# Graph attention with expert feed-forward: loads, score halves, parameters and split units rearranged

## The chip, the cores and the metric

The kernel runs on the 8 cores of one Trainium2 chip, each core on its own 128 of the 1024 nodes (for all 8 batches). The metric is device microseconds of the slowest core.

## What is computed

For every batch b of 8, with x of 1024 nodes by 128 features, adj a 0/1 matrix of 1024 by 1024:

```python
h = einsum('bnd,od->bno', layernorm(x), W)
e = (h @ a_left)[:, :, None] + (h @ a_right)[:, None, :]
e = where(e > 0, e, 0.2 * e); e = where(adj == 0, -1e9, e)
x = x + einsum('bij,bjd->bid', softmax(e), h)            # attention
n = layernorm(x)
w = softmax(mean(n, axis=0) @ Wr + br)                   # a weight per node and expert
h = relu(bn1(einsum('bfd,edh->bfeh', n, W1) + b1))
h = relu(bn2(einsum('bfeh,ehk->bfek', h, W2) + b2))
y = einsum('bfeh,ehd->bfed', h, Wo) + bo                 # 8 experts
x = x + einsum('bfed,fe->bfd', y, w)
```

All data are float32 but adj, which is int32. bn is a batch norm with given mean, variance, scale and shift.

## The kernel before

There is one block with an instruction stream written out by hand for each engine, and semaphores between them. Nothing is reordered by a planner: each engine works in the order of its code, and a wait holds back all that stands behind it on that engine.

**Attention** goes over the batches b = 0..7. SyncE issues all loads on one queue (L292 to L326): features `x_t` in X_SLOTS = 5 slots of 512 KB, `adj_t` in 3 slots of 512 KB, all parameters in `small`, and `w_raw` (W1, W2, Wo, 1.5 MB in one transfer). `load_x(b)` for b of 5 and more waits until batch b - 5 has been used three times: by `r_raw`, `xs` and by the residual. `load_adj(b)` waits for the mask of b - 3. VectorE computes statistics of the features (`batch_stats`, L640), a product with a vector for each of 8 tiles (`node_sums`, `dot`, L646), `own_sum`, `scores` (L680), the residual (L690), the statistics of the result, and `tokens_lo` (L720). GpSimd makes reciprocal roots (`rstd`, a power, L358), `r_kept`, `l_col` and the scaled features `xs` (L380). TensorE, in `row_scores(b)`, spreads `r_kept` over rows with 8 transposes (L890) and adds the mask with 2 matmuls (L896) into two PSUM banks named `rb`; ScalarE's `rising(b)` (called slope below, L473) reads all 1024 columns at once, `scores(b)` follows on VectorE, `exponentials(b)` (exp, L482) on ScalarE, then `transpose_probs`, two copies `probsT`, and `attend(b)` (16 matmuls, L923), `copy_attT` and `project(b)` (L931). In step s of the loop TensorE runs rows(s+1), project(s-1), transposes(s), attend(s); ScalarE runs exp(s), attT(s-1), slope(s+1), two copies, mask(s+2).

**The handover.** The weights are rounded to fp32r (`w1_hi` on ScalarE) with a remainder (`w1_lo`, `weights_lo`, L391 on GpSimd). On GpSimd there stand ahead of `weights_lo(0)` five instructions for the first layer's batch norm parameters (L426 to L434).

**Feed-forward** has 16 units k (expert k % 8, half k // 8 of the 1024 tokens). TensorE's loop over ticks runs `layer1(tick)` (3 matmuls of 512 columns, L973 to L975), `layer3(k)` for the units due in this tick (two of them in ticks 7 to 10), and `layer2(tick-1)`. A layer 2 unit is one fp32 matmul (L990, two records in the trace), but for the units in SPLIT2 = 9, 10, 12, 13 it is three fp32r matmuls (L995 to L998) of a rounded `a1_hi` (ScalarE, `round_a1`) and a remainder `a1_lo` (VectorE, `remainder1`, L754). VectorE's `gate(k)` (L740) makes `a2_g`, in G_SLOTS = 3 slots, from the second layer's result; `round_gated` (ScalarE) and `remainder2` (VectorE, L762) split it for layer 3, and `y_psum` counts layer 3 units and frees the slots. Shift and routing steps stand in ticks 9 and 11, `output(0)` (L786) behind gate(11).

**The start.** SyncE loads half of batch 0's features (256 KB), then `small` (117 KB), then the other half. VectorE takes the statistics of the first half, then those of W, and forms `Wc` (L796); GpSimd makes the second layer's scales `bn_s` from `small` (L399 to L403), which TensorE spreads (L1039) before rows(0).

Of the kernel before, what the change touches and what calls it, by code (L numbers as in the profile page):

```python
# [26 lines left out]
X_SLOTS = 5  # L27
XS_SLOTS = 3
G_SLOTS = 3
# [3 lines left out]
def gat_moe(nc, x_pairs, adj, smalls, weights, out):  # L33
# [14 lines left out]
    with ctx:  # L48
# [11 lines left out]
        small = sb("small", [P, smalls.shape[1]])  # L60
# [23 lines left out]
        x_t = sb("x_t", [P, X_SLOTS, TP * D * 2])  # L84
# [44 lines left out]
        a2 = sb("a2", [P, EARLY, HALF])  # L129
# [20 lines left out]
        small_loaded = sem("small_loaded")  # L150
        x_loaded = [sem(f"x_loaded{i}") for i in range(X_SLOTS)]
        x_first_loaded = sem("x_first_loaded")
        adj_loaded = [sem(f"adj_loaded{i}") for i in range(ADJ_SLOTS)]
        w_loaded = sem("w_loaded")
# [122 lines left out]
        SPLIT2 = [9, 10, 12, 13]  # L277
        W2_PARTS = [slice(P, 3 * P), slice(4 * P, 6 * P)]
# [5 lines left out]
        def w2_part(e):  # L284
            return 1 if e < 3 else 2
# [7 lines left out]
        def _(sp):  # L293
# [14 lines left out]
            for i, part in enumerate((x_first_loaded, x_loaded[0])):  # L308
                pairs = slice(i * TP // 2, (i + 1) * TP // 2)
                sp.dma_start(x_t[:, 0].rearrange("p (t n) -> p t n", t=TP)[:, pairs],  # L310
                             x_pairs[0, :, pairs].rearrange("p t d e -> p t (d e)")).then_inc(part, 16)
                if i == 0:
                    sp.dma_start(small[:], smalls).then_inc(small_loaded, 16)
# [23 lines left out]
        def _(pool):  # L337
# [22 lines left out]
            def node_scores(b):  # L360
# [3 lines left out]
                if b >= 2:  # L364
                    pool.wait_ge(rb_psum, b - 1)
                tt(r_kept[:, b % 2], r_raw[:, b % 2], n_rstd[:, b % 3], ALU.mult).then_inc(r_ready, 1)

            def own_score(b):

                pool.wait_ge(lw_ready, b + 1)  # L370
                if b >= 2:
                    pool.wait_ge(relu_ready, b - 1)
# [15 lines left out]

            def weights_lo(part):
# [8 lines left out]
            pool.wait_ge(small_loaded, 16)  # L398
# [7 lines left out]
            tt(bn_t[:, E:], pair[2][:, E:], pair[3][:, E:], ALU.subtract).then_inc(bn_step, 1)  # L406
            pool.wait_ge(bn_step, 3)
            pool.wait_ge(s2_ready, 1)
            tt(bn_t[:, E:], bn_t[:, E:], bn_s[:, E:], ALU.mult).then_inc(bn_step, 1)
            pool.wait_ge(bn_step, 4)  # L410
# [44 lines left out]
        def _(act):  # L455
# [3 lines left out]
            def non_edges(b):  # L459

                act.wait_ge(adj_loaded[b % ADJ_SLOTS], 16 * (b // ADJ_SLOTS + 1))
                if b >= 2:
                    act.wait_ge(rb_psum, b - 1)
# [142 lines left out]
            for tick in range(6, UNITS):  # L606
# [9 lines left out]
                if tick == 9:  # L616
                    round_a1(9)
# [542 lines left out]
```

## Time and profile before

| | before |
|---|---|
| median of 2 timed runs | 105.72 us (105.26 to 106.19) |
| profiled execution | 103.43 us |
| its span, slowest core (core 1) | 101.6 us |
| spans of the 8 cores | 98.4 to 101.6 us |
| busy in core 1: TensorE, VectorE, ScalarE, GpSimd | 87.9, 72.5, 70.8, 51.9 us |
| adj loads, issue to landing, median | 9.1 us |
| whole feature loads, issue to landing, median | 7.6 us |

Times in the profile are microseconds from the first instruction of the core's span. Busy times are sums of recorded lengths; neighbours on ScalarE and VectorE overlap by up to a tenth of a microsecond in the records, so an engine can be full at a little below its stretch. L numbers are lines of the kernel before.

### The profile page before, as it was taken

Reading aid. Unit: us, or ns where it says so; the run is one execution under the profiler, and the core shown is the slowest. Engines: PE = TensorE matmul, PEld = TensorE weight load, DVE = VectorE, ACT = ScalarE, POOL = GpSimd, SP = SyncE. Lnnn points to the kernel's source line nnn. Section 1 sums busy time; section 2 is a strip of 40 time slices with the busy share of each in tenths; the row PEclk is TensorE's granted clock in tenths of the full one; section 3 lists DMA queues with packets and bytes.
Section 4 is the critical chain, followed back from the end, with each engine's and each line's share of the span. In section 5 each row is a group of like instructions: output and inputs, shape, how many; then the busy total and the mean of one; then the engine's idle time right before and its main releaser. Section 6 shows DMA issues by size and latency. Waiting matters only on the chain.

```text
span 101.6 us, 1797 instructions; the slowest of 8 cores (98.4 to 101.6 us)
## 1 busy us (share of the span) xinstructions
PE 87.9 (87%) x517; PEld 71.6 (70%) x517; DVE 72.5 (71%) x281; ACT 70.8 (70%) x120; POOL 51.9 (51%) x74
## 2 busy tenths in 40 slices
PE   3629996697979897999975999999999999998980
PEld 3429976596979795979765896767566687686660
DVE  0087979999999919999181973253689887699670
ACT  5004667979797789789995668889856885685500
POOL 4069397998878854979999887730000000000000
PEclk9999999999999999999999999999999999999999
DMA  1988999900979999200000000000000000002003
GB/s 17 213 266 279 348 277 316 371 27 6 289 208 273 361 314 324 105 0 0 0 0 0 6 0 0 0 0 0 0 0 0 6 0 0 0 0 106 0 0 103
DMA packets 3177, 10.71 MB, mean 105 GB/s; under 512 B 352, under 2 KB 736, under 8 KB 3040
## 3 DMA queue, kind: packets, MB, share of 16 engines
q1 hardware_dynamic: 3168, 10.61, 33.7%
q8 instruction: 4, 0.07, 0.3%
q14 instruction: 5, 0.04, 0.2%
HBM read 10.08 MB, written 0.52 MB: 104 GB/s over the span
## 4 chain that ended last, share of the span: by engine, by line
PE 55%; DVE 14%; DMA 14%; POOL 7%; ACT 4%; issue 2%; DVEq 0%; SPq 0%; POOLq 0%
DMA x_t<-x_pairs 14%; PE bank L990 9%; PE bank L923 6%; PE bank L890 4%; PE bank L973 4%; POOL xs L380 4%; DVE n_stats L640 3%; PE bank L974 3%; PE bank L975 3%; ACT slope_part L473 3%; DVE y_out L646 3%; PE bank L1009 3%; PE bank L1012 3%; PE bank L1010 3%; DVE score L680 2%
## 5 line engine op out<-in xcount | busy, mean ns | idle before, releaser
L923 PE MATMUL bank<-probsT,xs 128*128 128x128 f32 x128 | 16.1, 279 | 2.9 <-ACT probsT L457 2.8
L923 PEld LDWEIGHTS bank<-probsT,xs 128*128 128x128 f32 x128 | 15.0, 192 | 3.8 <-issue 3.7
L640 DVE BATCH_NORM_STATS2 n_stats<-x_t 128x6 f32<-128x256 f32 x32 | 11.6, 412 | 7.6 <-DMA x_t<-x_pairs 7.6
L380 POOL TENSOR_TENSOR xs<-x_t,n_rstd 128x1024 f32<-128x1024 f32 x8 | 15.2, 1904 | 0.2 <-issue 0.2
L513 ACT ACTIVATE a<-bank,bn_t,bn_s 128x512 f32<-128x512 f32 x16 | 12.4, 773 | 4.1 <-PE bank L975 4.1
L646 DVE CUSTOM_DVE_ANT_0 y_out<-x_t,wr_b 128x128 f32<-128x128 f32 x64 | 14.6, 283 | 0.5 <-ACT wr_b L549 0.5
L358 POOL TENSOR_TENSOR n_rstd<-n_var,minus_half 128x8 f32<-128x8 f32 x8 | 14.1, 1767 | 0.7
L473 ACT ACTIVATE slope_part<-bank,l_col 128x1024 f32<-128x1024 f32 x8 | 8.9, 1117 | 3.9 <-PE bank L896 3.9
L990 PE MATMUL bank<-a,w_raw 128*128 128x512 f32 x22 | 11.3, 596 | 0.0
L457 ACT ACTIVATE a_hi<-a_g 128x512 fp32r<-128x512 f32 x12 | 7.5, 628 | 4.6 <-DVE a_g L740 4.6
L973 PE MATMUL bank<-xT_hi,w_hi 128*128 128x512 f32 x16 | 9.3, 581 | 1.1 <-POOL w_lo L391 1.1
L680 DVE CUSTOM_DVE_ANT_0 score<-bank,slope_part 128x1024 f32<-128x1024 f32 x8 | 9.7, 1215 | 0.6 <-ACT slope_part L473 0.6
L464 ACT ACTIVATE mask<-adj_t,big 128x1024 bf16<-128x1024 int32 x8 | 9.2, 1155 | 1.2 <-DMA adj_t<-adj 1.2
L890 PE MATMUL bank<-ident,r_kept 128*128 128x128 f32 x64 | 9.1, 289 | 1.1 <-DVE neg_max L680 1.0
L762 DVE TENSOR_TENSOR a_lo<-a_g,a_hi 128x512 fp32r<-128x512 f32 x12 | 8.2, 687 | 2.4 <-ACT a_hi L457 2.1
L482 ACT ACTIVATE probs<-score,neg_max 128x1024 f32<-128x1024 f32 x8 | 9.2, 1155 | 1.0 <-DVE neg_max L680 1.0
L890 PEld LDWEIGHTS bank<-ident,r_kept 128*128 128x128 f32 x64 | 7.9, 148 | 1.5 <-issue 1.4
L457 ACT ACTIVATE probsT<-bank 128x512 f32<-128x512 f32 x16 | 8.6, 598 | 0.0
L910 PE MATMUL bank<-ident,probs 128*128 128x128 f32 x64 | 8.3, 273 | 0.0
L910 PEld LDWEIGHTS bank<-ident,probs 128*128 128x128 f32 x64 | 7.3, 142 | 0.2 <-ACT probs L482 0.2
L740 DVE SCALAR_TENSOR_TENSOR a_g<-bank,neg_t,route_b 128x512 f32<-128x512 f32 x9 | 6.7, 745 | 0.6 <-PE bank L1012 0.3
L901 PE MATMUL bank<-ident 128*128 128x128 f32 x30 | 5.7, 358 | 1.6 <-POOL ident L343 1.6
(137 smaller groups left out, 181.8 us busy)
## 6 DMA issues: line engine op xcount, KB each, us to landing
adj_t<-adj SPq DMA_DIRECT2D x8, 512.0 KB, 9.1
x_t<-x_pairs SPq DMA_DIRECT2D x7, 512.0 KB, 7.6
w_raw<-weights SPq DMA_DIRECT2D x1, 1536.0 KB, 10.7
x_t<-x_pairs SPq DMA_DIRECT2D x2, 256.0 KB, 4.8
out_T<-y_out SPq DMA_DIRECT2D x1, 256.0 KB, 2.1
out_T<-y_out SPq DMA_DIRECT2D x2, 128.0 KB, 1.9
small<-smalls SPq DMA_DIRECT2D x1, 117.0 KB, 4.6
```

What stands on the lines that cost most here:

```text
L358: tt(n_rstd[:, b % 3], n_var[:, b % 2], minus_half[:, 0:T], ALU.pow).then_inc(n_rstd_ready, 1)
L380: tt(xs[:, b % XS_SLOTS].rearrange("p (t e) d -> p t e d", e=2), pair_view(x_t[:, b % X_SLOTS]), n_rstd[:, b % 3].rearrange("p (t e) -> p ...
L457: return nc.scalar.activation(dst, src, ACT.Copy)
L473: nc.scalar.activation(slope_part[:, b % 2], rb, ACT.Relu, bias=l_col[:, b % 2:b % 2 + 1], scale=1.0 / KEEP).then_inc(relu_ready, 1)
L513: nc.scalar.activation(a1[:, k % A1_SLOTS], bank[:, k % 2], ACT.Relu, bias=bn_t[:, e:e + 1], scale=bn_s[:, e:e + 1]).then_inc(a1_ready, 1)
L640: last = v.bn_stats(n_stats[:, b % 2, t], x_t[:, b % X_SLOTS, t * 2 * D:(t + 1) * 2 * D])
L646: return v.tensor_tensor_reduce(products, pair_view(x_t[:, b % X_SLOTS])[:, t // 2, t % 2], weights, 1.0, 0.0, ALU.mult, ALU.add, out)
L890: mm(rb[:, t * P:(t + 1) * P], r_kept[:, b % 2, t:t + 1].to_broadcast([P, P]), ident[:], start=(t % 4 == 0), stop=False, is_transpose=True)
L910: last = nc.tensor.transpose(bank[:, 2 + h, t * P:(t + 1) * P], probs[:, b % 2, q * P:(q + 1) * P], ident[:])
L923: last = mm(attT_ps, xs[:, b % XS_SLOTS, t], probsT[:, b % 2, t * P:(t + 1) * P], start=(t == 0), stop=(t == T - 1))
L973: mm(bank[:, k % 2], w1_hi[:, cols], xT_hi[:, half(h)], start=True, stop=False)
L990: mm(bank[:, 2 + k % 2], w_raw[:, 1, e * P:(e + 1) * P], a1[:, k % A1_SLOTS], start=True, stop=True).then_inc(z2_ready, 1)
```

## The change

Loads: X_SLOTS goes from 5 to 6, G_SLOTS from 3 to 4; the early `a2` buffer now lies in feature slots 2 to 4. Parameters (padded to 256 columns) and the first half of batch 0's features come as one tensor `front` in one transfer of 384 KB. The weights come in three transfers of 512 KB: Wo ahead of batch 6's features, W1 behind batch 7's, W2 last. Attention: `row_scores` counts each half on its own, and ScalarE's slope runs on 512 columns twice; tokens_lo(0) moves from step 5 to step 6. Start: VectorE takes the statistics of W ahead of those of the features. GpSimd: the batch norm parameters of both layers are made early, between rstd(0) and rstd(2). Feed-forward: SPLIT2 becomes units 7 to 14, with W2 rounded in two halves; shift and routing steps stand two ticks earlier, and output(0) follows gate(9).

```diff
-X_SLOTS = 5
+X_SLOTS = 6
-G_SLOTS = 3
+G_SLOTS = 4
...
-        a2 = sb("a2", [P, EARLY, HALF])
+        a2 = x_t[:, 2:2 + EARLY // 2].rearrange("p s (h n) -> p (s h) n", n=HALF)
...
-        SPLIT2 = [9, 10, 12, 13]
-        W2_PARTS = [slice(P, 3 * P), slice(4 * P, 6 * P)]
+        SPLIT2 = list(range(7, LAST))
+        W2_PARTS = [half(1), half(0)]
...
+            def load_weights(i):
+                sp.dma_start(w_raw[:, i], weights[:, i].rearrange("p e n -> p (e n)")).then_inc(w_loaded[i], 16)
+
+            sp.dma_start(front_sb[:, 0:SMALL + PAIRS // 2], front).then_inc(front_loaded, 16)
+            sp.dma_start(x_t[:, 0, PAIRS // 2:], x_pairs[0, :, TP // 2:].rearrange("p t d e -> p (t d e)")).then_inc(x_loaded[0], 16)
...
             load_x(5)
-            sp.dma_start(w_raw[:].rearrange("p w n -> p (w n)"), weights.rearrange("p w e n -> p (w e n)")).then_inc(w_loaded, 16)
             load_adj(5)
-            for b in (6, 7):
-                load_x(b)
-                load_adj(b)
+            load_weights(2)
+            load_x(6)
+            load_adj(6)
+            load_x(7)
+            load_weights(0)
+            load_adj(7)
+            load_weights(1)
...
             rstd(0)
-            tt(bn_t[:, E:], pair[2][:, E:], pair[3][:, E:], ALU.subtract).then_inc(bn_step, 1)
...
+            tt(bn_s[:, 0:E], bn_t[:, 0:E], minus_half[:, 0:E], ALU.pow).then_inc(bn_step, 1)
             rstd(1)
             node_scores(1)
             own_score(1)
             scaled(0)
+            pool.wait_ge(bn_step, 3)
+            tt(bn_s[:, 0:E], bn_s[:, 0:E], pair[1][:, 0:E], ALU.mult).then_inc(bn_step, 1)
+            tt(bn_t[:], pair[2], pair[3], ALU.subtract).then_inc(bn_step, 1)
...
+            tt(bn_t[:], bn_t[:], bn_s[:], ALU.mult).then_inc(bn_step, 1)
...
+            tt(bn_t[:], bn_t[:], pair[4], ALU.add).then_inc(bn_step, 1)
...
-            tt(bn_s[:, 0:E], bn_t[:, 0:E], minus_half[:, 0:E], ALU.pow).then_inc(bn_step, 1)
-            pool.wait_ge(bn_step, 7)
...
             weights_lo(0)
...
-                act.wait_ge(rb_psum, b + 1)
...
-                nc.scalar.activation(slope_part[:, b % 2], rb, ACT.Relu, bias=l_col[:, b % 2:b % 2 + 1],
-                                     scale=1.0 / KEEP).then_inc(relu_ready, 1)
+                for h in range(2):
+                    act.wait_ge(rb_psum, 2 * b + h + 1)
+                    nc.scalar.activation(slope_part[:, b % 2, half(h)], rb[:, half(h)], ACT.Relu, bias=l_col[:, b % 2:b % 2 + 1],
+                                         scale=1.0 / KEEP).then_inc(relu_ready, 1)
...
-            batch_stats(0, range(TP // 2))
-            dve.wait_ge(small_loaded, 16)
+            dve.wait_ge(front_loaded, 16)
             v.bn_stats(W_stats[:], W_sb).then_inc(W_step, 1)
+            batch_stats(0, range(1))
             dve.wait_ge(W_step, 1)
             v.bn_aggr(W_mean[:], W_stats[:]).then_inc(W_step, 1)
+            batch_stats(0, range(1, TP // 2))
             dve.wait_ge(W_step, 2)
             v.tensor_scalar(Wc[:], W_sb, W_mean[:, 0:1], None, ALU.subtract).then_inc(W_step, 1)
...
-                if s in (5, 7):
-                    tokens_lo((s - 5) // 2)
+                if s in (6, 7):
+                    tokens_lo(s - 6)
...
+                if k in (4, 6):
+                    remainder1(7 if k == 4 else 8)
                 if k == 7:
                     remainder2(7)
-                    remainder1(9)
-                if k == 8:
-                    remainder1(10)
-                if k in (11, 12):
+                if k in (7, 8):
+                    remainder1(k + 2)
+                if k == 9:
+                    output(0, y_ready)
+                if 10 <= k < LAST - 1:
                     remainder1(k + 1)
                 if 8 <= k < LAST - 1:
                     remainder2(k)
-                if k == E + 3:
-                    output(0, y_ready)
...
+                rows(0)
                 if b == 0:
+                    rows(1)
                     pe.wait_ge(neg_ident_ready, 1)
                 pe.wait_ge(mask_ready, b + 1)
-                for h in range(2):
-                    last = mm(bank[:, h], neg_ident[:], mask[:, b % 2, half(h)], start=False, stop=True)
-                last.then_inc(rb_psum, 1)
+                non_edges(0)
+                if b >= 1:
+                    rows(1)
+                non_edges(1)
```

Here `rows(h)` is the four transposes of half h and `non_edges(h)` its mask matmul, which counts `rb_psum`.

## Rows read from the trace of the kernel before

**Rows 1.** Cores view: span and mean granted TensorE clock.
```profile
core 1: 101.6 us, clock 0.999
...
core 4: 98.4 us, clock 1.000
```

**Rows 2.** Table by stretches, core 1: length, busy each (instructions), clock, DMA share, GB/s.
```profile
20.50:25.60 5.10, 4.41 (x39) 4.04 (x38) 5.06 (x29) 4.41 (x8) 4.60 (x6) 1.00 0.03 11
...
43.30:48.70 5.40, 5.23 (x43) 4.66 (x42) 5.31 (x30) 5.17 (x9) 4.61 (x7) 1.00 0.00 0
...
70.00:78.00 8.00, 8.00 (x28) 4.90 (x27) 6.43 (x10) 5.94 (x10) 0.00 (x0) 1.00 0.00 0
```

**Rows 3.** Timeline, VectorE, cores 1 and 4: start, length, instruction, [idle before, releaser].
```profile
37.88 0.43 DVE L640 BATCH_NORM_STATS2 n_stats<-x_t 128x6 f32<-128x256 f32 x1 [2.15 <-DMA x_t<-x_pairs]
...
33.93 0.42 DVE L640 BATCH_NORM_STATS2 n_stats<-x_t 128x6 f32<-128x256 f32 x1
```

**Rows 4.** Timeline of SyncE's queue, core 1: the issues of loads.
```profile
15.66 0.33 SPq L306 DMA_DIRECT2D adj_t<-adj  x1
...
23.41 0.33 SPq L300 DMA_DIRECT2D x_t<-x_pairs  x1
...
23.78 0.69 SPq L324 DMA_DIRECT2D w_raw<-weights  x1
...
28.49 0.33 SPq L300 DMA_DIRECT2D x_t<-x_pairs  x1
```

**Rows 5.** Timeline, TensorE and ScalarE, core 1: rows of the scores and slope.
```profile
26.26 1.04 PE L890 MATMUL bank<-ident,r_kept 128*128 128x128 f32 x8
...
27.77 1.12 ACT L473 ACTIVATE slope_part<-bank,l_col 128x1024 f32<-128x1024 f32 x1 [0.69 <-PE bank L896]
```

**Rows 6.** Timeline, ScalarE, core 1: exponentials of batch 5.
```profile
43.29 1.15 ACT L482 ACTIVATE probs<-score,neg_max 128x1024 f32<-128x1024 f32 x1 [0.75 <-DVE neg_max L680]
```

**Rows 7.** Timeline, VectorE, core 1: residual 1, tokens_lo(0), residual 5.
```profile
28.06 0.35 DVE L690 SCALAR_TENSOR_TENSOR x<-bank,row_rcp,x_t 128x128 f32<-128x128 f32 x1 [0.30 <-PE bank L931]
...
43.57 0.41 DVE L720 TENSOR_TENSOR xT_lo<-bank,xT_hi 128x256 fp32r<-128x256 f32 x1
...
50.78 0.35 DVE L690 SCALAR_TENSOR_TENSOR x<-bank,row_rcp,x_t 128x128 f32<-128x128 f32 x1 [2.17 <-PE bank L931]
```

**Rows 8.** Timeline, GpSimd and TensorE, core 1: the handover to the first layer.
```profile
51.30 1.64 POOL L426 TENSOR_TENSOR bn_s<-bn_t,minus_half 128x8 f32<-128x8 f32 x1
...
54.02 1.26 POOL L391 TENSOR_TENSOR w_lo<-w_raw,w_hi 128x512 fp32r<-128x512 f32 x1
...
55.43 0.47 PE L973 MATMUL bank<-xT_hi,w_hi 128*128 128x512 f32 x1 [1.06 <-POOL w_lo L391]
```

**Rows 9.** Groups by form, core 1: busy and mean ns | idle before.
```profile
L520 ACT ACTIVATE a<-bank,bn_t 128x512 f32<-128x512 f32 x6 | 4.1, 688 | 1.0 <-PE bank L990 0.8
...
L740 DVE SCALAR_TENSOR_TENSOR a_g<-bank,neg_t,route_b 128x512 f32<-128x512 f32 x9 | 6.7, 745 | 0.6 <-PE bank L1012 0.3 <-PE bank L990 0.2
```

**Rows 10.** Chain that ended last (start, length), and timeline of a VectorE remainder, core 1.
```profile
87.73 0.86 PE bank L990 x2
...
89.96 0.23 PE bank L995
...
92.74 0.50 PE bank L998
...
94.83 0.69 DVE L762 TENSOR_TENSOR a_lo<-a_g,a_hi 128x512 fp32r<-128x512 f32 x1 [0.70 <-ACT a_hi L457]
```

**Rows 11.** Timelines of the start: core 1 (VectorE, GpSimd), then core 0 (VectorE twice).
```profile
5.46 0.75 DVE L640 BATCH_NORM_STATS2 n_stats<-x_t 128x6 f32<-128x256 f32 x2 [5.46 <-DMA x_t<-x_pairs]
...
5.79 0.21 POOL L399 TENSOR_SCALAR bn_t<-small 128x16 f32<-128x16 f32 x1 [3.86 <-DMA small<-smalls]
...
3.46 0.75 DVE L640 BATCH_NORM_STATS2 n_stats<-x_t 128x6 f32<-128x256 f32 x2 [3.46 <-DMA x_t<-x_pairs]
...
4.49 0.29 DVE L792 BATCH_NORM_STATS2 W_stats<-small 128x6 f32<-128x128 f32 x1 [0.28 <-DMA small<-smalls]
```

More of the change, by code:

```diff
@@ L26, with gat_moe @@
 ADJ_SLOTS = 3
-X_SLOTS = 5
+X_SLOTS = 6
 XS_SLOTS = 3
-G_SLOTS = 3
+G_SLOTS = 4
 A1_SLOTS = 4
 EARLY = 6
-def gat_moe(nc, x_pairs, adj, smalls, weights, out):
+def gat_moe(nc, front, x_pairs, adj, weights, out):
     B, _, TP, D, _ = x_pairs.shape
@@ L610, in _ @@
                 relu1(tick)
-                if tick in SPLIT2 and tick != 9:
+                if tick in SPLIT2:
                     round_a1(tick)
@@ L624, in _ @@
                     copy(routeT[:], routeT_ps).then_inc(routeT_ready, 1)
-                if tick == 12:
+                if tick == 10:
                     act.wait_ge(yc_psum, 1)
@@ L888, in row_scores, with rows, non_edges @@
                     pe.wait_ge(score_ready, b)
-                for t in range(T):
-                    mm(rb[:, t * P:(t + 1) * P], r_kept[:, b % 2, t:t + 1].to_broadcast([P, P]), ident[:], start=(t % 4 == 0),
-                       stop=False, is_transpose=True)
+                def rows(h):
+                    for t in range(4 * h, 4 * h + 4):
+                        mm(rb[:, t * P:(t + 1) * P], r_kept[:, b % 2, t:t + 1].to_broadcast([P, P]), ident[:], start=(t % 4 == 0),
+                           stop=False, is_transpose=True)
+                def non_edges(h):
+                    mm(bank[:, h], neg_ident[:], mask[:, b % 2, half(h)], start=False, stop=True).then_inc(rb_psum, 1)
+                rows(0)
                 if b == 0:
+                    rows(1)
                     pe.wait_ge(neg_ident_ready, 1)
                 pe.wait_ge(mask_ready, b + 1)
-                for h in range(2):
-                    last = mm(bank[:, h], neg_ident[:], mask[:, b % 2, half(h)], start=False, stop=True)
-                last.then_inc(rb_psum, 1)
+                non_edges(0)
+                if b >= 1:
+                    rows(1)
+                non_edges(1)
             def keep_warm(n):
@@ L1113, in _ @@
                     layer2(tick - 1)
-                if tick == 9:
+                if tick == 7:
                     pe.wait_ge(rtb_ready, 2)
@@ L1119, in _ @@
                     nc.tensor.transpose(routeT_ps, route[:], ident[:]).then_inc(routeT_psum, 1)
-                if tick == 11:
+                if tick == 9:
                     pe.wait_ge(shift_ready, 1)
@@ L1150 @@
         adj_rows = adj[:, rows].reshape(B, P, tiles, P)[:, :, order].reshape(B, P, N)
-        in_maps.append(dict(x_pairs=np.ascontiguousarray(x_pairs),
-                            adj=np.ascontiguousarray(adj_rows), smalls=smalls, weights=weights))
+        front = np.concatenate([smalls, x_pairs[0, :, :tiles // 4].reshape(P, -1)], axis=1)
+        in_maps.append(dict(front=np.ascontiguousarray(front), x_pairs=np.ascontiguousarray(x_pairs),
+                            adj=np.ascontiguousarray(adj_rows), weights=weights))
     nc = bacc.Bacc("TRN2", target_bir_lowering=False, num_devices=CORES)
```

71 lines of the change are left out of this document (29 added, 42 removed).

## Prediction, made before the changed kernel ran

> **What bounds the kernel now.** I read the cores view first. The slowest core, core 1, spans 101.6 us, core 4 the least, 98.4, both at a granted clock of 1.00 within 0.001, the 2.4 GHz level [rows 1]. The profiled execution took 103.43 us, so 1.8 us lie around the span; the median of the timed runs is 105.72, 2.3 us more than the profiled one. I work out a difference in core 1's span and take it off 105.72.
>
> The table by stretches shows two stages. In a stretch of one batch, 20.5 to 25.6 us, VectorE is busy 5.06 of 5.10 us and TensorE 4.41; from 70 us on TensorE is busy 8.00 of 8.00 [rows 2]. So a microsecond saved in the first stage has to be VectorE's, in the second TensorE's, and the handover between them, 43 to 55 us, where ScalarE has 5.17 of 5.40, has to be read step by step.
>
> In the first stage VectorE has one large hole: the statistics of batch 6 wait 2.15 us for their features, until 37.88 us; in core 4 the same statistics start at 33.93 with no wait, most of why it is faster [rows 3]. The queue's own rows tell the cause. Batch 5's features are issued at 23.41, 1.5 MB of weights right behind them at 23.78, then adj 5, and batch 6 at 28.49, once residual 1 has freed its slot; it lands 9.4 us later, behind the weights. Between adj 4 at 15.66 and 23.41 nothing was issued [rows 4], and the stretch from 20.5 moved 11 GB/s [rows 2].
>
> **The change, part by part.**
>
> *Loads.* A sixth slot lets batch 5 go behind adj 4, at 15.7 instead of 23.41, and adj 5 when mask 2 is done, about 20.7. Then come only 0.5 MB of weights, then batch 6 when residual 0 is done, at 23.4. In the old run 3 MB (batch 5, weights, adj 5, batch 6) took from 23.41 to 37.88, 0.21 MB a microsecond. By that rate the 1.5 MB of adj 5, weights and batch 6, sent from 20.7 on, land in 7 us, near 28 to 31, and are wanted at 35.3. The two added weight issues, some 0.4 us each of SyncE's time, stand ahead of loads that wait for a slot anyway; without that cover they cost 0.8. Gain: 2.15 us of VectorE idle; bounds 0 and 2.15.
>
> *Halves of the row scores.* ScalarE waits 0.69 us for the next batch's rows: transposes and mask matmuls from 26.26, slope at 27.77 [rows 5]. Half of that TensorE work (1.3 us) is ready 0.65 us sooner. The second half is not, so slope ends about 0.5 us sooner. The loop of rows, slope, copies and attend gets shorter by that, but VectorE, with 4.8 to 5.1 us of work in a batch of 5.1, stays the bound. What it gains are its short waits: 0.30 us at residual 1 [rows 7], about 0.1 elsewhere: 0.4. The price is ScalarE's: the nearest row, 512 columns with a bias, took 0.688 us [rows 9], two of them 1.38 against 1.12 for the whole [rows 5], so at most 0.26 a batch; I take 0.2, as neighbours overlap a little, and count it where ScalarE has no gap, batches 6 and 7: 0.4. Bounds: a gain of 0.5 to a loss of 8 x 0.26 = 2.1.
> By the Trainium skill ("ScalarE: Activation LUTs", What ACT_TABLE_LOAD costs) an activation with a pointer bias takes about 280 ns plus 0.833 ns a column, and neighbours overlap by 93 ns: a rule against splitting, which makes it dearer by 0.19 us a batch, an estimate. The rows' bound of 0.26 would give a loss of 0.5 where the rule gives 0.4.
>
> *tokens_lo(0) one batch later.* It leaves VectorE's full stretch, where it stands at 43.57 for 0.41 us (0.3 of VectorE's time), for one in which VectorE waits 2.17 us [rows 7]: 0.3 gained.
>
> *Attention up to exp(7).* At score 6 VectorE is 2.15 + 0.4 + 0.3 = 2.85 us ahead. From there ScalarE decides. Today exp(5) waited 0.75 us for VectorE at 43.29 [rows 6], and behind it ScalarE is full [rows 2]. Followed instruction by instruction, mask 7 and the two normalisations of batches 2 and 3 hold exp(6) up, which leaves 0.3 less, and the halves cost 0.4: 2.15 us. Bounds: 1.0 (ScalarE can't use VectorE's lead beyond its 0.75 and some 0.25) and 2.85.
>
> *GpSimd's batchnorm parameters.* The five instructions from 51.30 to 54.02, ahead of w_lo(0), leave; the first layer waited 1.06 us for w_lo, until 55.43 [rows 8]. In their absence w_lo(0) follows xs(7) and ScalarE's w_hi(0) and is done near 49.5, before attend(6) ends, near 52. The whole wait goes: 1.06. In their new place the power instruction (1.64) stands where GpSimd waits for batch 1's statistics and three short ones have left, so nothing; the five short ones behind scaled(0) add about 1.1 us, less 0.4 of a wait there, and r_kept(2) comes 0.7 us later, while TensorE is in attend(0) and its rows(2) are 1.7 us off. Were that cover gone, 0.7 once.
>
> *Feed-forward.* Four more units are three matmuls of 0.23 in place of 0.86: 4 x 0.16 = 0.64. output(0) leaves the place where it made remainder 13 late: that unit's last matmul began at 92.74 and, back to back, would have at 92.32: 0.42 [rows 10]. Together 1.06, if VectorE keeps up. A tick gives it a gate, 0.745 [rows 9], and two remainders of 0.69 [rows 10], 2.1 us by durations and 1.9 with the overlap of neighbours, against TensorE's nine matmuls, 2.1. In the ticks with two third-layer units it has five such, 3.2, against 2.8, and lives on the lead of the fourth gate slot, which takes away its waits for y_psum. Followed unit by unit the lead holds, with 0.05 to 0.4 us left; for that thin edge I take off 0.2: 0.85. Bounds 0 and 1.06, a loss being the slower rival below. ScalarE's four more roundings, some 0.6 each, lie inside ticks of which it fills 1.8 of 2.1.
>
> *Front transfer.* In core 1 features start VectorE at 5.46 and parameters GpSimd at 5.79; in core 0 features come at 3.46 and parameters at 4.49 [rows 11]. One transfer of 384 KB for 256 and 117 lands when the second did. Wc then stands behind 1.5 us of VectorE work, near 7.2 instead of 6.95, and TensorE's scales and rows behind it: loss 0.25, less 0.1 for the early half of slope 0. I take 0.15. Bounds: a gain of 0.3 (landing as the first did) and a loss of 0.7 (core 0, Wc a whole microsecond behind the features).
>
> **Sum:** 2.15 + 1.06 + 0.85 - 0.15 = 3.9 us. Span 101.6 to 97.7, profiled execution 103.43 to 99.5, median 105.72 to 101.8.
>
> **Rivals.**
> *Attention does not shorten.* The load wait goes, but ScalarE or TensorE takes its place at once. Then 1.06 + 0.85 - 0.15 = 1.8 and at most some 0.4 stay: 103.5 to 103.9. For it: ScalarE's full stretch [rows 2]. Against: it waited 0.75 for VectorE just before, and exp(4) stood behind a mask that was itself late for adj 5, now loaded 4 us sooner. Chance 0.15.
> *More comes.* The timed runs are 2.3 us above the profiled one; if half of that or more is the same load wait, it goes too: 100.6 or less. Chance 0.13.
> *Slower: feed-forward ticks become a chain.* If gate, ScalarE's rounding and both remainders follow one another (0.745 + the 0.70 that a remainder waits today [rows 10] + 0.69 + 0.69 = 2.8 us), each of eight ticks is 0.7 longer: 5.6 us and no 0.85. 105.72 - 3.05 + 5.6 = 108.3. It decides from 0.4 us a tick on, where it has eaten the 3.05. Against: the second remainder needs only relu1 and fills just that wait. Chance 0.04.
> *The front harms.* The merged transfer lands 1 to 2 us late (batch 6's took 9.4 in a full queue [rows 4]): 102.8 to 103.8. Chance 0.08.
> The forecast itself, 100.6 to 103.0, has 0.60.
>
> **How the numbers follow.** About 2% is what a measurement of this kernel can tell from no change, so faster is below 103.6. The forecast, the larger gain, most of the front case and a little of the first rival make 0.80; within 2% 0.16; slower 0.04. For 8 in 10 the range takes the forecast's bounds, the first rival above and half of the larger gain below: 99.9 to 104.0.
>
> **What would show it.** Right: batch 5 issued near 15.7 and batch 6 near 23.4, no wait of batch 6's statistics for a load; in the slowest core a first L973 near 52 with no wait for w_lo; slope as 16 instructions of 0.6 to 0.69 us; from that L973 to the last output 43 us, against 43.8 today; no TensorE wait for a remainder above 0.3. Wrong: statistics past batch 1 still waiting for a load, a first L973 after 54, TensorE gaps ahead of the added split matmuls, or Wc after 7.6 in a core whose parameters land as before.

## The result and the profile after

The changed kernel takes 99.73 us (median of 11 runs, 99.59 to 99.83); the kernel before, on the same chip, 105.12 us (10 runs, 103.67 to 109.48). The ratio is 0.9546, interval 0.9515 to 0.9578, so it is faster. 99.73 lies 0.17 under the low end of the forecast range of 99.9 to 104.0; the ratio times 105.72, the median that the forecast started from, is 100.9, inside it. The case called "more comes" had 0.13; this is nearest to it. In some executions the cores of one die ran longer at a lower granted clock: the ratios, and the medians of the experiments and of the kernel before beside them, leave these out, while the medians above count all.

The cores view of the kernel after, against 98.4 to 101.6 us before [rows 1]:

```profile
core 1: 97.4 us, clock 1.000
...
core 7: 97.8 us, clock 0.997
```

These are the least and the most of the eight. The profiled execution took 99.66 us, against 103.43: a difference of 3.8, which is what the sum gave. Yet neither the medians (5.4 us apart, 4.7 by the ratio) nor the stages agree with the sum. Four starts split a core's time: the first and the last `score` (VectorE), the first matmul of layer 1, and the second of VectorE's two last outputs. Means over the 8 cores of one profiled execution, worked out from the views of these lines in each core and good to 0.05 us, in us (the expectations' 42.85 us for the feed-forward is this last stretch too, by the chain and to the first of the two outputs, in core 7):

```
kernel                        start   attention  handover  feed-forward  last output
                              to      score(0)   score(7)  layer 1 to    starts at
                              score(0) to (7)    to layer1 last output
before                        13.76   36.46      3.55      43.38         97.15
after                         13.09   35.85      2.39      43.45         94.78
e1 first transfer apart       13.70   35.92      2.35      43.48         95.45
e2 loads as before            13.16   37.41      2.36      43.50         96.44
e3 parameters late            13.04   34.80      3.41      43.43         94.67
e4 parameters spread          13.41   34.48      2.39      43.44         93.71
e5 slope whole                13.68   36.41      2.39      43.45         95.92
e6 old split                  13.40   35.62      2.39      43.51         94.92
e7 spread, units 9 to 14      13.64   34.51      2.35      43.14         93.64
e8 spread, GpSimd put off     12.96   34.76      2.38      43.44         93.54
e9 output(0) late             13.20   35.79      2.37      43.66         95.03
e10 e7 again                  13.12   34.46      2.38      43.12         93.09
e11 loads alone               14.21   36.23      3.10      43.67         97.21
e12 loads and halves          14.44   34.66      3.39      43.71         96.20
```

From before to after, core 1 against core 7 (the slowest of each), the two last outputs begin at 98.46 and 94.61: 1.5 us come from the start, 1.1 from attention, 1.3 from the handover, and 0.05 is lost in the feed-forward.

**Loads.** SyncE's queue after, core 7 (start, length, instruction):

```profile
14.26 0.56 SPq L300 DMA_DIRECT2D front_sb<-x_pairs  x1
...
19.16 0.43 SPq L309 DMA_DIRECT2D w_raw<-weights  x1
23.30 0.33 SPq L300 DMA_DIRECT2D front_sb<-x_pairs  x1
```

Batch 5 leaves at 14.26 instead of 23.41, batch 6 at 23.30 instead of 28.49 [rows 4]. VectorE's statistics of batch 6 follow its score without a wait, where [rows 3] had 2.15 us:

```profile
34.01 1.21 DVE L679 CUSTOM_DVE_ANT_0 score<-bank,slope_part 128x1024 f32<-128x1024 f32 x1
...
35.15 0.42 DVE L639 BATCH_NORM_STATS2 n_stats<-front_sb 128x6 f32<-128x256 f32 x1
```

The table by stretches, core 7 (same columns as [rows 2]), shows the queue at work in the stretch that had moved 11 GB/s, and ScalarE full from 43.3:

```profile
20.50:25.60 5.10, 4.38 (x37) 3.96 (x36) 5.10 (x24) 3.94 (x6) 4.84 (x6) 1.00 0.97 312
43.30:48.70 5.40, 5.23 (x45) 4.75 (x44) 3.36 (x17) 5.40 (x12) 5.22 (x6) 1.00 0.00 0
```

**A product that stands still.** VectorE is 5.10 of 5.10 us busy in the first of these stretches with 24 instructions, where it had 29. The timelines of GpSimd and VectorE, core 7, tell why:

```profile
19.81 1.90 POOL L382 TENSOR_TENSOR xs<-front_sb,n_rstd 128x1024 f32<-128x1024 f32 x1
```

```profile
19.05 1.05 DVE L639 BATCH_NORM_STATS2 n_stats<-front_sb 128x6 f32<-128x256 f32 x3
20.02 1.84 DVE L645 CUSTOM_DVE_ANT_0 y_out<-front_sb,wr_b 128x128 f32<-128x128 f32 x1
...
21.79 0.28 DVE L645 CUSTOM_DVE_ANT_0 y_out<-front_sb,wr_b 128x128 f32<-128x128 f32 x1
```

The first product of batch 3 takes 1.84 us where its neighbours take 0.28, and ends 0.15 us after GpSimd's scaled features of batch 1, xs(1), are done. It counts as busy, so no view of waits names it. The five parameter instructions stand just ahead of GpSimd's work for batch 2 and of xs(1), from 15.62 to 17.43. In all eight cores the longest product is 1.06 to 1.84 us.

**Handover.** TensorE and GpSimd, core 7, against [rows 8]: the first layer starts at 51.52, not 55.43, and waits for no w_lo.

```profile
48.40 1.26 POOL L397 TENSOR_TENSOR w_lo<-w_raw,w_hi 128x512 fp32r<-128x512 f32 x1
```

```profile
51.52 0.48 PE L981 MATMUL bank<-xT_hi,w_hi 128*128 128x512 f32 x1
```

**Feed-forward.** From the chain that ended last, core 7 (start, length), and from its waits between 51.5 and 94.7 us (total, times, longest):

```profile
83.63 0.23 PE bank L1020
83.94 0.47 PE bank L1003
...
84.64 0.43 PE bank L1006
...
86.93 0.50 PE bank L1006
```

```profile
PEld bank L1006 <- DVE a_lo L753: 1.0, 3, 0.4
...
PEld bank L1020 <- DVE a_lo L761: 0.7, 2, 0.5
...
PEld bank L1003 <- DVE a_g L739: 0.5, 1, 0.5
```

Undisturbed, a matmul of 512 columns takes 0.23 us of the chain. Pieces of 0.43 to 0.50 are the places where VectorE's gate or remainder came late. With a fourth line (L1013, a_g, 0.2) the waits for VectorE's gates and remainders make 2.4 us.

### The profile page after: what moved, and what is told of

The parts are those of the page before. It is cut to its first block, busy times and chain, and to the rows that moved or that the text cites. A ratio compares the mean times of both kernels' runs of the same rounds, so it can differ in the third digit from the quotient of the medians.

```text
span 97.8 us, 1826 instructions; the slowest of 8 cores (97.4 to 97.8 us)
## 1 busy us (share of the span) xinstructions
PE 87.0 (89%) x521; PEld 70.6 (72%) x521; DVE 75.6 (77%) x285; ACT 74.6 (76%) x132; POOL 53.2 (54%) x71
## 4 chain that ended last, share of the span: by engine, by line
PE 42%; DVE 34%; ACT 8%; DMA 5%; issue 5%; POOL 2%; SPq 0%; DVEq 0%; ACTq 0%
DVE y_out L645 11%; DVE n_stats L639 9%; DVE score L679 7%; PE bank L998 6%; DMA front_sb<-x_pairs 5%; PE bank L931 4%; PE bank L981 4%; PE bank L983 4%; PE bank L982 4%; PE bank L1020 2%; ACT slope_part L474 2%; PE bank L1006 2%; PE bank L1017 2%; PE bank L1018 2%; PE bank L1003 2%
## 5 line engine op out<-in xcount | busy, mean ns | idle before, releaser
L645 DVE CUSTOM_DVE_ANT_0 y_out<-front_sb,wr_b 128x128 f32<-128x128 f32 x64 | 16.2, 307 | 0.0
L382 POOL TENSOR_TENSOR xs<-front_sb,n_rstd 128x1024 f32<-128x1024 f32 x8 | 15.2, 1906 | 0.0
L639 DVE BATCH_NORM_STATS2 n_stats<-front_sb 128x6 f32<-128x256 f32 x32 | 11.6, 409 | 1.2 <-DMA front_sb<-x_pairs 1.2
L891 PE MATMUL bank<-ident,r_kept 128*128 128x128 f32 x64 | 9.6, 275 | 2.5 <-DVE neg_max L679 1.8
L474 ACT ACTIVATE slope_part<-bank,l_col 128x512 f32<-128x512 f32 x16 | 10.1, 689 | 1.2 <-PE bank L895 1.2
L891 PEld LDWEIGHTS bank<-ident,r_kept 128*128 128x128 f32 x64 | 7.3, 137 | 4.0 <-POOL r_kept L368 1.9
L981 PE MATMUL bank<-xT_hi,w_hi 128*128 128x512 f32 x16 | 8.1, 506 | 0.0
L998 PE MATMUL bank<-a,w_raw 128*128 128x512 f32 x14 | 7.2, 599 | 0.0
L909 PE MATMUL bank<-ident 128*128 128x128 f32 x30 | 5.2, 335 | 1.6 <-POOL ident L345 1.6
```

What stands on the lines that cost most here:

```text
L382: tt(xs[:, b % XS_SLOTS].rearrange("p (t e) d -> p t e d", e=2), pair_view(x_t[:, b % X_SLOTS]), n_rstd[:, b % 3].rearrange("p (t e) -> p ...
L474: nc.scalar.activation(slope_part[:, b % 2, half(h)], rb[:, half(h)], ACT.Relu, bias=l_col[:, b % 2:b % 2 + 1], scale=1.0 / KEEP).then_inc ...
L639: last = v.bn_stats(n_stats[:, b % 2, t], x_t[:, b % X_SLOTS, t * 2 * D:(t + 1) * 2 * D])
L645: return v.tensor_tensor_reduce(products, pair_view(x_t[:, b % X_SLOTS])[:, t // 2, t % 2], weights, 1.0, 0.0, ALU.mult, ALU.add, out)
L891: mm(rb[:, t * P:(t + 1) * P], r_kept[:, b % 2, t:t + 1].to_broadcast([P, P]), ident[:], start=(t % 4 == 0), stop=False, is_transpose=True)
L998: mm(bank[:, 2 + k % 2], w_raw[:, 1, e * P:(e + 1) * P], a1[:, k % A1_SLOTS], start=True, stop=True).then_inc(z2_ready, 1)
```

## The experiments

The kernel before stood beside each group of them, each group on another chip: 105.48 us (e1 to e4), 105.38 (e5 to e7), 104.42 (e8 to e10), 105.34 (e11, e12). The ratios are to these. The changed kernel itself ran on none of these chips, so differences to its 99.73 us and to its profile cross chips; that it takes the same there is not shown, but e3, e6 and e9, on three of the four, lie within 0.2 us of it.

### The start: e1, the first transfer taken apart

```diff
-            sp.dma_start(front_sb[:, 0:SMALL + PAIRS // 2], front).then_inc(front_loaded, 16)
+            sp.dma_start(x_t[:, 0, 0:PAIRS // 2], x_pairs[0, :, 0:TP // 2].rearrange("p t d e -> p (t d e)")).then_inc(x_first_loaded, 16)
+            sp.dma_start(front_sb[:, 0:USED], front[:, 0:USED]).then_inc(front_loaded, 16)
...
+            batch_stats(0, range(TP // 2))
             dve.wait_ge(front_loaded, 16)
             v.bn_stats(W_stats[:], W_sb).then_inc(W_step, 1)
-            batch_stats(0, range(1))
```

> The changed kernel with its start undone: first features (256 KB) and parameters (117 KB) in two transfers again, VectorE taking the feature statistics first. The changed kernel took 99.73 us and its eight cores start VectorE between 3.7 and 4.5 us; in the kernel before they did between 3.5 and 5.5 and the slowest core was the one that started last. Theory A (one transfer makes the cores start alike, which is where most of the gain above the forecast 3.9 us comes from): slowest core again 1 to 1.5 us later at its first VectorE instruction than the fastest, time 100.5 to 101.3. Theory B (the landing of the first transfer is luck of the execution, and the forecast's small loss of 0.15 us holds): time 99.5 to 99.9.

Measured: 100.54 us (100.13 to 100.76), ratio 0.9558 (0.9474 to 0.9642), in theory A's range. score(0) starts 0.6 us later in the mean of the cores, the other stages keep their length, and the spans go from 97.6 to 98.7 us instead of 97.4 to 97.8. VectorE in core 6:

```profile
3.56 0.75 DVE L642 BATCH_NORM_STATS2 n_stats<-front_sb 128x6 f32<-128x256 f32 x2 [3.56 <-DMA front_sb<-x_pairs]
5.54 0.29 DVE L794 BATCH_NORM_STATS2 W_stats<-front_sb 128x6 f32<-128x128 f32 x1 [1.23 <-DMA front_sb<-front]
```

The start undone costs 0.8 us. Theory A's reason was not quite it: core 6 began first of all and yet was among the two slowest, as it then waited 1.23 us for the parameters. A core needs both pieces; the statistics of W begin at 4.60 to 5.63 us here and at 3.70 to 4.54 in the changed kernel. The edit also takes the features' statistics first again; what the transfer and what this order brings was not tried apart. And 0.6 us of start is a rough size: by the table score(0) starts at 12.96 to 13.68 us in the ten executions with one transfer and at 13.70 to 14.44 in the four with two.

### The loads: e2 undone, e11 and e12 alone

```diff
-X_SLOTS = 6
+X_SLOTS = 5
...
+            sp.dma_start(w_raw[:].rearrange("p w n -> p (w n)"), weights.rearrange("p w e n -> p (w e n)")).then_inc(w_loaded[0], 16)
             load_adj(5)
-            load_weights(2)
-            load_x(6)
...
+            for b in (6, 7):
+                load_x(b)
+                load_adj(b)
```

> The changed kernel with the loads undone: 5 feature slots, weights in one transfer of 1.5 MB between batch 5 and adj 5, early a2 in a buffer of its own. Theory A (the load wait was worth its 2.15 us in the slowest core, and more in runs without the profiler, where the kernel before ran 1.7 us above its profiled execution): VectorE waits 1 to 3 us for batch 6 again, time 101.5 to 103.0, with a spread of cores above 1.5 us. Theory B (other engines would have filled the gap, so the loads were worth little): below 100.7.

Measured: 102.21 us (101.54 to 102.45), ratio 0.9708 (0.9586 to 0.983). Attention is 1.6 us longer in the mean, and every core waits 1.04 to 1.96 us for batch 6; core 1:

```profile
37.01 0.43 DVE L636 BATCH_NORM_STATS2 n_stats<-front_sb 128x6 f32<-128x256 f32 x1 [1.96 <-DMA front_sb<-x_pairs]
```

So the loads are worth 2.5 us of the median: theory A, but for its spread of cores (1.3 us, said above 1.5). From the other side (with e1's, e3's, e5's, e6's and e9's edits all made, so that little but the loads is left):

> From the other side: the kernel before with only the stream of loads changed (six slots of features, Wo, W1 and W2 in three transfers between the features and adjacency of batches 6 and 7). Undone are the single first transfer, the halves, the new place of GpSimd's parameters, the four extra splits and the earlier output(0); left in beside the loads are the small moves in the feed-forward's order (shift, transposes, tokens_lo). Theory A (the loads are the largest term, 2.6 us when they were undone alone, and they take the waits for batch 6 away in every core): no VectorE wait for batch 6 over 0.1 us, median 102.4 to 103.2 us against the kernel before's 105.3, and a spread between runs of under 1.5 us. Theory B (the loads pay only together with the shorter attention, which else hides them): 104 us or more.

Measured: 102.91 us (102.34 to 103.69), ratio 0.9809 (0.9698 to 0.992); no wait for batch 6 in any core. That is 2.4 us under the kernel before's median and 2.0 by the ratio, theory A; the interval of the ratio leaves the size open by more than a microsecond. In four timed runs of each on this chip, the slowest core spans 103.3 us in the mean before (102.5 to 103.8) and 101.2 with the new loads (100.6 to 101.9); the mean over all cores goes from 101.0 to 100.1, and the fastest core doesn't gain (98.7 to 99.0, and 99.3 to 99.6). So the late batch 6 strikes some cores and not others, and the metric takes the worst. Before's profiled execution was a mild one: its slowest core spans 101.6 us. That, and a later start of e11's (14.21 for 13.76 us), is why its last output, in the table, starts no earlier in the mean of the cores than before's (97.21 and 97.15 us).

e12 adds the halves to e11 (e5's edit left out):

> The kernel of the run before this one with the halves put back (two rising slopes of 512 columns, the second half's rows behind the first mask product). Theory A (undone alone, the halves cost 0.7 us of attention: score(7) began at 49.6 in place of 49.0 us): 0.5 to 1.0 us faster than that kernel, the time from score(2) to score(7) shorter by as much. Theory B (that difference came with the other parts, as ScalarE's price of the halves, 0.15 us a batch, cancels it otherwise): within 0.3 us of that kernel.

Measured: 101.76 us (101.42 to 102.22), ratio 0.9678 (0.9595 to 0.976), 1.15 us below e11: theory A, a little over its range. Attention is 1.6 us shorter, and the handover 0.3 longer. ScalarE's slopes of e11 and then of e12, core 7:

```profile
L482 ACT ACTIVATE slope_part<-bank,l_col 128x1024 f32<-128x1024 f32 x8 | 9.0, 1120 | 4.1 <-PE bank L900 4.1
```

```profile
L483 ACT ACTIVATE slope_part<-bank,l_col 128x512 f32<-128x512 f32 x16 | 10.1, 691 | 0.7 <-PE bank L901 0.6
```

The halves cost ScalarE 1.1 us of work in eight batches (0.14 a batch) and save it 3.4 us of waits for TensorE.

### The halves in the changed kernel: e5

```diff
-                for h in range(2):
-                    act.wait_ge(rb_psum, 2 * b + h + 1)
...
+                act.wait_ge(rb_psum, 2 * b + 2)
+                nc.scalar.activation(slope_part[:, b % 2], rb, ACT.Relu, bias=l_col[:, b % 2:b % 2 + 1],
+                                     scale=1.0 / KEEP).then_inc(relu_ready, 2)
...
-                if b >= 1:
-                    rows(1)
```

> The changed kernel with the slope of ScalarE in one piece again (one activation of 1024 columns in place of two of 512), and all eight rows of a batch ahead of both mask products again; everything else as changed. Theory A (the halves pay: what TensorE's mask product of the second half and ScalarE's first half do side by side outweighs the second start of an activation): the median rises by 0.3 to 1.5 us over the changed kernel's 99.7 us, and ScalarE gets 1.2 us of busy time back (8.9 us in slopes in place of 10.1), while the time from score(2) to score(6) grows. Theory B (the halves' price of 0.07 to 0.15 us a batch on ScalarE, which is nearly full in this stage, is as large as their gain): within 0.3 us of 99.7. Theory C (they cost more than they bring): under 99.4 us.

Measured: 101.10 us (100.31 to 101.40), ratio 0.9602 (0.9491 to 0.9713). This is theory A. Attention is 0.6 us longer (36.41 for 35.85), and a product stands still for less here: the longest is 1.36 us in the mean of the cores, 1.66 in the changed kernel. By these numbers the halves are worth some 0.9 us of attention, an estimate.

The start of this profiled execution (102.42 us, not in the median) is not to be compared: score(0) begins at 15.8 and 15.0 us in cores 4 and 5, which waited 2.74 and 2.34 us for the first adj, against 0.52 in core 0. In core 4 something more happened (ScalarE, TensorE, and the table by stretches with the columns of [rows 2]):

```profile
12.25 1.15 ACT L464 ACTIVATE mask<-adj_t,big 128x1024 bf16<-128x1024 int32 x1 [2.74 <-DMA adj_t<-adj]
...
13.54 1.01 PE L894 MATMUL bank<-mask,neg_ident 128*128 128x512 bf16 x2 [2.70 <-ACT mask L464]
...
12.00:14.00 2.00, 0.46 (x2) 0.21 (x3) 0.74 (x8) 1.15 (x1) 1.92 (x4) 0.76 1.06 363
14.00:16.00 2.00, 2.00 (x10) 1.91 (x9) 0.18 (x1) 1.33 (x2) 1.84 (x5) 0.50 0.81 127
```

TensorE stood for 2.70 us, up to 13.54; near the end of this its granted clock fell to 0.50, the 1.2 GHz level, from 13.05 to 16.46 us; the two mask products took 1.01 us, against 0.59 in core 0 at the full clock. e12's core 2 shows the same (clock 0.50 from 13.65 to 17.06 us, score(0) at 15.86). Such a stretch lowers the mean clock of a core to 0.983. In the runs that the ratios count, the mean clock is below 0.99 in 12 of 128 core executions of the kernel before and in 1 of 96 of the changed kernel; how many of these lie at the start is not known, as timed runs have no trace.

### GpSimd's parameters: e3, e4 and e8

e3 puts them back where they were, behind the loop and ahead of `weights_lo(0)`:

```diff
             scaled(0)
-            tt(bn_s[:, 0:E], bn_s[:, 0:E], pair[1][:, 0:E], ALU.mult).then_inc(bn_step, 1)
-            tt(bn_t[:], pair[2], pair[3], ALU.subtract).then_inc(bn_step, 1)
...
+            tt(bn_s[:, 0:E], bn_t[:, 0:E], minus_half[:, 0:E], ALU.pow).then_inc(bn_step, 1)
...
             weights_lo(0)
```

> The changed kernel with GpSimd's batch norm parameters in their old places. In the changed kernel one product of batch 3 on VectorE took 1.84 us in place of 0.28, while GpSimd's xs(1), pushed back by the five moved instructions, ran from 19.81 to 21.71; it ended as xs(1) did. Theory A (a VectorE instruction with two operands in SBUF stands still while GpSimd's xs runs, and the moved instructions pushed xs onto it): that product falls to 0.3 to 0.9 us, VectorE gains about 1 us, the first layer waits about 1 us for w_lo again, time 99.5 to 99.9, no change. Theory B (the long product has another cause, such as the transfers): it stays at 1.8 and the time grows by the 1.06 us of the w_lo wait, to 100.8.

Measured: 99.56 us (99.53 to 100.02), ratio 0.9479 (0.9398 to 0.9561), theory A. The wait for w_lo is back, in core 7:

```profile
51.31 0.47 PE L987 MATMUL bank<-xT_hi,w_hi 128*128 128x512 f32 x1 [0.77 <-POOL w_lo L397]
```

but attention is 1.05 us shorter, and no product is longer than 0.85 us. The move won 1.0 us in the handover and lost 1.05 in attention: nothing in sum.

e4 keeps them early but takes the five apart: one directly behind the power instruction, the other four, as `parameter_step(0)` to `(3)`, behind scaled(1) to scaled(4):

```diff
             scaled(0)
-            tt(bn_s[:, 0:E], bn_s[:, 0:E], pair[1][:, 0:E], ALU.mult).then_inc(bn_step, 1)
-            tt(bn_t[:], pair[2], pair[3], ALU.subtract).then_inc(bn_step, 1)
...
                 scaled(b - 1)
+                if b in (2, 3, 4, 5):
+                    parameter_step(b - 2)
```

> The changed kernel with the five short parameter instructions of GpSimd spread: one behind the power, one behind each of scaled(1) to scaled(4). Theory A (overlap of xs with VectorE's products stops VectorE): xs(1) starts near 18.3 us and ends before the products of batch 3 begin at 20.0, that product is 0.3 to 0.5 us, every later step up to the handover is 1.0 to 1.5 us earlier, time 98.3 to 98.8. Theory B (another cause): product stays at 1.8, time 99.6 to 99.8.

Measured: 98.61 us (98.06 to 98.75), ratio 0.9359 (0.9199 to 0.9519), theory A. Attention 34.48, handover 2.39 us, longest product 0.33 us: both gains at once, 1.1 us below the changed kernel.

e8 is e4 with GpSimd put off a little at the place where the five had stood:

```diff
             scaled(0)
+            for i in range(2):
+                tt(idle_work[:, i], minus_half[:], minus_half[:], ALU.mult)
```

> The variant with the parameters' instructions spread over GpSimd's loop (98.7 us, no long product), and between scaled(0) and the loop two small multiplications of constants on GpSimd, whose result nobody reads (0.27 us each by the parameters' own rows). They put off xs(1) by about 0.5 us, unless GpSimd's idle time of 0.45 us ahead of n_var(2) absorbs them. Theory A (a two-operand product of VectorE cannot start while GpSimd's xs runs): the first product of batch 3 ends when xs(1) ends; with xs(1) put off by d the product lasts 0.28 us or, where xs(1) still runs at its start, as long as xs(1) has left, so at most about 0.6 us here, and nothing is lost beyond that: median 98.6 to 99.3 us. Theory B (it is the parameters' instructions and their waits that held VectorE, not the time of xs): no product over 0.35 us anywhere, median 98.5 to 98.9 us.

Measured: 98.53 us (98.37 to 98.53), ratio 0.9453 (0.9362 to 0.9545). GpSimd's xs(1) and VectorE's first product of batch 3, in core 0 and then in core 3:

```profile
18.28 1.90 POOL L383 TENSOR_TENSOR xs<-front_sb,n_rstd 128x1024 f32<-128x1024 f32 x1
```

```profile
19.71 0.62 DVE L657 CUSTOM_DVE_ANT_0 y_out<-front_sb,wr_b 128x128 f32<-128x128 f32 x1
```

```profile
17.93 1.90 POOL L383 TENSOR_TENSOR xs<-front_sb,n_rstd 128x1024 f32<-128x1024 f32 x1
```

```profile
19.78 0.27 DVE L657 CUSTOM_DVE_ANT_0 y_out<-front_sb,wr_b 128x128 f32<-128x128 f32 x1
```

In core 0 xs(1) ends at 20.18 and the product at 20.33, 0.15 later, as in the changed kernel. In core 3 xs(1) ends at 19.83, 0.05 after the product's start, and nothing is held. The added instructions touch nothing of the parameters, so theory B falls: what holds the product is that xs runs. The lengths decide it (0.62 us in seven cores, where theory B had none over 0.35), not the median, which is 0.1 us under theory A's range and inside theory B's. All runs bear it out: in the 14 profiled executions 72 products begin with 0.27 to 1.70 us of an xs left, and each ends 0.15 us after it; 136 begin with at most 0.13 us left and take 0.26 to 0.33 us.

### The feed-forward: e6, e9, e7 and e10

e6 splits the four units of before again, and leaves out the remainders of the others:

```diff
-        SPLIT2 = list(range(7, LAST))
+        SPLIT2 = [9, 10, 12, 13]
...
-                if k in (4, 6):
-                    remainder1(7 if k == 4 else 8)
...
-                if 10 <= k < LAST - 1:
+                if k in (11, 12):
                     remainder1(k + 1)
```

> The changed kernel with only the units 9, 10, 12 and 13 of layer 2 split, as before (units 7, 8, 11 and 14 go unsplit again through TensorE, and VectorE's and ScalarE's pieces for them are gone); output(0) stays at its new place. Theory A (the four extra splits shorten TensorE's own work by about 0.16 us each, but VectorE then hands its remainders over late and TensorE stands short for them, so their 0.64 us is mostly lost): the feed-forward from the first layer1 to the last output, 42.85 us in the changed kernel, is 42.7 to 43.1 us, and the median 99.5 to 100.0 us. Theory B (the splits brought their 0.64 us and something else in the feed-forward cost as much, the earlier output(0) first of all): the feed-forward is 43.4 us or more, the median 100.2 to 100.6 us.

Measured: 99.79 us (99.73 to 99.99), ratio 0.9496 (0.9424 to 0.9568); feed-forward 43.51 us, against 43.45. Theory A: the four splits brought 0.06 us, no more than the table is good to.

e9 moves output(0) from behind gate(9) to behind gate(11):

```diff
-                if k == 9:
-                    output(0, y_ready)
...
+                if k == E + 3:
+                    output(0, y_ready)
```

> The changed kernel with output(0) back behind unit 11 instead of unit 9 on VectorE; nothing else. Theory A (the forecast's term of 0.42 us for the earlier output(0) is real: in its old place it puts off remainders that TensorE waits for): the feed-forward from the first layer1 to the last output is 43.1 to 43.4 us, the median 99.9 to 100.3 us. Theory B (it only changes which remainder is late, as VectorE has the same work in the last ticks): within 0.15 us of the changed kernel's 42.85 us, median within 0.3 us of 99.7.

Measured: 99.85 us (99.83 to 99.91), ratio 0.9585 (0.9493 to 0.9677). The feed-forward is 0.21 us longer, half of the 0.42, the median 0.12: between the theories.

e7 and e10 are one kernel: e4's edit, and units 9 to 14 split.

```diff
-        SPLIT2 = list(range(7, LAST))
+        SPLIT2 = list(range(9, LAST))
...
-                if k in (4, 6):
-                    remainder1(7 if k == 4 else 8)
```

> The earlier variant with the parameters' instructions spread over GpSimd's loop (98.7 us), and with the units 9 to 14 split instead of 7 to 14: the two extra remainders that VectorE had in the ticks in which it also does its others are gone. Theory A (late remainders of VectorE eat the splits' gain): the same or up to 0.5 us faster than 98.7 us, with less idle time of TensorE ahead of layer 2. Theory B (each split is worth its 0.16 us): 98.9 to 99.1 us.

> The fastest version so far once more, with more rounds: parameters spread over GpSimd's loop, units 9 to 14 of layer 2 split. Theory A (port collision of 1.5 us gone, 0.3 to 0.4 us less idle time in the feed-forward): 98.3 to 98.9 us, ratio to the kernel before 0.93 to 0.945. The rival, that the earlier 98.7 us was a lucky draw: 99.3 us or more.

Measured: in e7 98.67 us (98.06 to 99.26), ratio 0.9385 (0.9292 to 0.9478), and in e10 98.39 us (98.0 to 98.67, 6 runs), ratio 0.9449 (0.9365 to 0.9533). Both are theory A. The feed-forward is 0.3 us shorter than with eight splits (e4), in every core of both runs, though it has two splits less. TensorE's waits in e10, core 7, from 49.6 to 92.8 us:

```profile
PEld bank L1010 <- DVE a_g L748: 0.5, 1, 0.5
...
PEld bank L1013 <- DVE a_lo L762: 0.4, 1, 0.4
```

With two further lines of 0.2, 1.3 us of waits for gates and remainders are left of the 2.4 above. The median alone would not tell e7 from e4; the stage does. e10 has the lowest median of all that ran, 1.3 us below the changed kernel; e8 is within 0.15 of it.

## Why the prediction was right and wrong, step by step

The direction was right, and the number too high: by 2.1 us against the median, by 0.9 against the ratio times 105.72.

**"I work out a difference in core 1's span and take it off 105.72."** This step failed, and with it the size. It took the 2.3 us between the profiled execution and the median as something that stays. The 105.72 was two runs, both above the 105.12 of all ten, and the ratio stands for 104.5: 1.2 of the 2.1 us lie there. The other 0.9 is a gap that closed, to 99.66 profiled and 99.73 us after. With only the loads old (e2) the two lie 0.7 us apart, with only the loads new (e11) 0.6; so the loads do not account for it alone, and what else does stays open. In part it was the clock: in the sixteen runs of the kernel before that the experiments' ratios count, the slowest core spans 103.1 us in the mean and the slowest one at the full clock 102.7; in the profiled execution it was 101.6. The spread of the cores was 3.2 us before and is 0.4 after. The text had more of the load wait as a rival and gave it 0.13, though the rows of cores 1 and 4 already showed a wait that some cores had and others not [rows 1, 3].

**Loads: 2.15.** The mechanism was right: batch 5 is issued at 14.3 (said 15.7, in a core that started 1.5 us later), batch 6 at 23.3 (said 23.4), and no wait is left. The size held too: 2.0 to 2.5 on the metric (e11, e2).

**Halves: 0.4 gained, 0.4 lost.** The price was well judged (0.14 a batch, 0.2 taken). The gain was mis-sized: 1.6 us of attention in e12 (1.15 on the metric), 0.6 to 0.9 in the changed kernel. I counted only VectorE's waits in the rows of core 1 and left out that ScalarE and TensorE, which wait for each other in each batch (3.4 us in sum), hand VectorE its scores late.

**GpSimd's parameters: 1.06, and their new place at nothing.** The handover's term was right: 1.16 in the mean. The second half failed: I asked who waits for r_kept(2), and left out what xs(1), moved by the same instructions, meets on VectorE. It cost 1.05 us of attention (e3), as much as the term itself. The trace before showed the collision, small, in core 0:

```profile
18.80 1.91 POOL L380 TENSOR_TENSOR xs<-x_t,n_rstd 128x1024 f32<-128x1024 f32 x1
```

```profile
20.00 0.85 DVE L646 CUSTOM_DVE_ANT_0 y_out<-x_t,wr_b 128x128 f32<-128x128 f32 x1
```

**Attention as a whole: 2.15.** Core 1 to core 7 it is 1.1: the loads' gain and the halves' unforeseen one, less the stall.

**Feed-forward: 0.85.** Failed: nothing came (43.38 before, 43.45 after). "If VectorE keeps up" and "with 0.05 to 0.4 us left" were the condition; it did not keep up, by 0.20 to 0.27 us in each of three places of the chain shown above, and 2.4 us of waits in all; the text had called waits above 0.3 us for a remainder a thing that would not be, and the longest is 0.5. The splits are worth 0.06 (0.64 said), output(0) 0.21 (0.42 said). The other moves in the feed-forward's order lose about 0.3 us (e11 43.67, before 43.38); which of them was not tried.

**Front transfer: -0.15.** Wrong in sign: 0.6 us of start in the mean, 0.8 on the metric (e1, transfer and order of the statistics together). I read one slow and one fast core and priced the average transfer; with two transfers a core goes by the later of them.

**The rivals.** "Attention does not shorten" and "the front harms" fell. The chain in the feed-forward came in part, by single late remainders of up to 0.5 us, not in each tick. In sum the errors of the profiled span cancelled: +1.7 at the start, -1.1 in attention, +0.2 in the handover and -0.9 in the feed-forward make 3.8 of 3.9. That these agree is luck.

## What to carry to other kernels

Where the metric is the slowest of several cores, read the waits in all of them: a load that is late in some cores costs its worst case, and taking it away, or making the cores start alike, gains more than the mean shows. A core that waits for a load can lose a second time, as TensorE stands meanwhile and can go on at half its clock. When instructions are moved on GpSimd, see what its long two-operand instruction behind them will then run beside on VectorE; compare the longest with the median length of each instruction, since such a stall counts as busy. Taking work off an engine that bounds a stage pays only if the engine that feeds it has room for what is added: splitting six units did better than eight.

## What the runs showed of the hardware

A VectorE product with two operands in SBUF (`y_out<-x,wr_b`, 0.28 us) did not proceed while GpSimd's xs of 1.90 us ran: 72 times in 14 executions it began 0.27 to 1.70 us ahead of the end of xs, and each time it ended 0.15 us after it (1.84 us long in the changed kernel, 0.62 in e8); started 0.05 us ahead, it took its usual time (0.27). `score` and the statistics, each with one operand in SBUF, ran beside an xs at their full pace (in the changed kernel, core 0, a score of 1.22 us from 28.83 beside an xs from 28.76; in e8 statistics of 0.42 beside the xs from 18.28). The Trainium skill, "SBUF — State Buffer", section "SBUF: two separate sides", says that VectorE and GpSimd share a pair of ports that one instruction holds to its end, and counts a VectorE operation with two SBUF inputs, against a GpSimd one that reads SBUF, among those that need it. The 72 products agree.

On TensorE, waits of up to 0.4 and 0.5 us at a weight load showed up as 0.20 to 0.27 us more in the chain than the 0.23 of an undisturbed matmul. ScalarE's two activations of 512 columns took 1.26 us in a row (e12), against 1.12 for one of 1024 (e11).

In two cores, of 112 profiled, TensorE's granted clock fell before the last microsecond of the span: near the end of an idle time of TensorE of 2.70 us (e5, core 4) and 2.28 us (e12, core 2) it went to 0.50, the 1.2 GHz level, and stayed there for 3.41 us. Two mask products took 1.01 us there and 0.59 at the full clock.
